# Sums of the experts' rows in three sets without branches, with own buffers; pads and row stores in another order

**Trace summary.** One profiled execution on the slowest core, in us unless ns is written; L12 is line 12 of the kernel. 1 busy time (PEld: TensorE's weight loads), 2 busy tenths in 40 slices (PEclk: granted clock), 3 DMA queues, 4 the chain that ended last, 5 costly groups with the idle time before them and its releaser, 6 DMA issues.

```text
span 786.8 us, 23371 instructions
## 1 busy us (share of the span) xinstructions
PE 700.7 (89%) x4739; PEld 546.4 (69%) x4740; DVE 597.2 (76%) x2815; ACT 591.7 (75%) x1426; POOL 525.5 (67%) x555
## 2 busy tenths in 40 slices
PE   4777799999999999999999999999999987499920
PEld 3766677778777877777877777777777665366610
DVE  6798898888888888888888888888887652166636
ACT  4666788888888888888888888888888754277720
POOL 3045557777777777777777777777777777666630
PEclk9898999999999999999999999999999998799975
DMA  5842333333333333333333333333322222599959
GB/s 142 304 162 65 93 96 109 107 106 110 106 104 107 104 103 106 100 104 102 104 99 103 89 106 93 104 103 107 94 81 80 83 79 82 191 297 300 320 184 360
DMA packets 78751, 104.06 MB, mean 132 GB/s; under 512 B 15856, under 2 KB 52720, under 8 KB 78048
## 3 DMA queue, kind: packets, MB, share of 16 engines
q1 hardware_dynamic: 57072, 59.06, 26.4%
q0 software_dynamic: 17008, 35.90, 13.6%
q10 hardware_dynamic: 4608, 8.39, 2.8%
HBM read 57.97 MB, written 45.32 MB: 131 GB/s over the span
## 4 chain that ended last, share of the span: by engine, by line
PE 62%; POOL 10%; issue 9%; DMA 4%; DVE 2%; SPq 0%; POOLq 0%; ACT 0%; DVEq 0%
PE bH L658 22%; PE bO L669 12%; PE bE L552 10%; PE bXH L650 6%; POOL expert_rows L516 5%; POOL dispatched L502 4%; PE bXH L646 4%; PE bE L568 2%; PE bR L588 2%; DMA al_h2T<-expert_rows 1%; PE bT L540 1%; PE bE L580 1%; DMA xg<-dispatched 1%; DMA sel_lk<-expert_rows 1%; DMA expert_rows<-yo,xg 1%
## 5 line engine op out<-in xcount | busy, mean ns | idle before, releaser
L516 POOL DMA_INDIRECT expert_rows<-yo,xg x271 | 270.4, 998 | 100.4 <-issue 76.3
L502 POOL DMA_INDIRECT dispatched<-hx,slot x256 | 248.2, 969 | 129.7 <-issue 82.9
L658 PE MATMUL bH<-w,xh 128*128 x542 | 280.4, 599 | 0.3 <-issue 0.3
L669 PEld LDWEIGHTS bO<-w3s,xh 128*128 128x128 f32 x1084 | 162.6, 192 | 137.4 <-issue 136.5
L1100 DVE TENSOR_TENSOR hid<-sl,bH 128x256 f32<-128x256 f32 x271 | 112.0, 414 | 98.8 <-ACT sl L770 89.8
L669 PE MATMUL bO<-w3s,xh 128*128 x1084 | 167.6, 278 | 1.9 <-ACT yo L774 1.5
L770 ACT ACTIVATE sl<-bH 128x256 f32<-128x256 f32 x271 | 103.5, 382 | 65.6 <-PE bH L658 62.9
L766 ACT ACTIVATE xh<-bXH 128x384 f32<-128x384 f32 (+1 forms) x274 | 131.9, 481 | 25.8 <-PE bXH L650 18.4
L552 PE MATMUL bE<-sc,hT 128*128 128x128 f32 x1024 | 139.1, 283 | 8.4 <-ACT sc L697 4.0
L552 PEld LDWEIGHTS bE<-sc,hT 128*128 128x128 f32 x1024 | 128.4, 198 | 11.5 <-issue 6.0
L774 ACT ACTIVATE yo<-bO,xg 128x128 f32<-128x128 f32 x271 | 99.5, 367 | 30.2 <-DMA expert_rows<-yo,xg 8.3
(11 more groups left out here) (127 smaller groups left out, 855.2 us busy)
## 6 DMA issues: line engine op xcount, KB each, us to landing
xg<-dispatched SPq DMA_DIRECT2D x271, 65.0 KB
xall<-in_x SPq DMA_DIRECT2D x32, 256.0 KB
adji<-in_adj_t SPq DMA_DIRECT2D x32, 256.0 KB
sc<-expert_rows SPq DMA_DIRECT2D x16, 512.0 KB
out_x<-xall ACTq DMA_DIRECT2D x32, 256.0 KB, 5.0
expert_rows<-yo,xg POOLq DMA_INDIRECT x271
w<-in_w SPq DMA_DIRECT2D x4, 1024.0 KB, 7.1
dispatched<-hx,slot POOLq DMA_INDIRECT x256, 2.3
```

The source lines that it names most:

```text
L502: nc.gpsimd.indirect_dma_start(out=xs[:, :], out_offset=bass.IndirectOffsetOnAxis(ap=slot[b][:, n:n + 1], axis=0), in_=hx[b][:, n * ROW:(n ...
L516: nc.gpsimd.indirect_dma_start(out=y[:, :], out_offset=bass.IndirectOffsetOnAxis(ap=xg[o % RING][:, D:D + 1].bitcast(U32), axis=0), in_=yo ...
L658: nc.tensor.matmul(bH[h_ % 2][:, :], xh[h_ % 2][:, 0:P], w12[:, bass.ds(e * (2 * HID), 2 * HID)], start=True, stop=True).then_inc(s_hp, 1)
L669: last = nc.tensor.matmul(bO[:, 0:D], xh[(c - 1) % 2][:, (1 + h) * P:(2 + h) * P], w3s[:, bass.ds(e * (2 * D) + h * D, D)], start=(h == 0) ...
```

**Old kernel.**

- median of three runs: 788.24 us
- profiled execution, its own time: 788.62 us
- its span: 786.8 us
- mean granted TensorE clock: 0.956
- PE busy: 700.7 us (89%)
- VectorE (DVE) busy: 597.2 us (76%)
- ScalarE (ACT) busy: 591.7 us (75%)
- GpSimd (POOL) busy: 525.5 us (67%)
- 271 scatters of `expert_rows`, mean: 998 ns
- 256 scatters of `dispatched`, mean: 969 ns

**Computes.**

```python
# hn = layernorm(x);  e_k = leaky((hn * a_k) @ hn.T) for k = 0..3, selected by adj == k + 1
x = x + sigmoid(selected) @ hn + bias
h = layernorm(x)
logits = h @ gate_w + gate_b                     # 16 experts
top_probs, top_idx = top_k(softmax(logits), 2)   # then normalised to sum 1
expert_out[e] = (silu(h @ w1[e]) * (h @ w2[e])) @ w3[e]
x = x + sum over the two chosen experts of top_probs * expert_out
```

**Change tried.**

- The sums come in three sets: groups 0 to 10, one every fourth tile from tile 184 on; groups 11 to 22, one every second tile from tile 240 on; groups 23 to 31 behind the loop, loaded once 264 tiles are stored (not all 271).
- No branch stands around them. For each set VectorE works out (`settle`) whether all its rows are stored by then. If not, its loads read a spare block of `expert_rows`, and at the end, if any set was not complete, all 32 sums run once more.
- The sums have ten buffers for loads (four as before, two of their own, four of others that are free by then) and eight for results; `xall` is no longer overwritten, so that a sum can be repeated.
- The pads' transfer stands ahead of the last group's dispatches, no longer behind them.
- Stores of rows from tile 212 on are issued six steps behind the tile, not four.

```diff
+PUT_OFF, OFF_FROM = 2, 212
-EARLY = 20
-COVER = 27
-FIRST_SUM = TPG * (COVER + 1) + TPG
+NEAR, NEAR_COVER, NEAR_STEP = 11, 20, 4
+NEAR_FROM = TPG * (NEAR_COVER + 1) + RING
+EARLY, COVER, FIRST_SUM, SUM_STEP = 23, 27, 240, 2
+STORED = 264
...
-                 ("F", 5), ("CP3", 0), ("SLOT", 2), ("MIX", ALL), ("H1A", -1), ("D0", 2), ("D1", 2), ("D2", 2), ("D3", 2),
-                 ("F", 6), ("LIST", 2), ("MIX", 4), ("T2", 1), ("PADS", 2), ("MIX", 8), ("TANH", 0),
+                 ("F", 5), ("CP3", 0), ("SLOT", 2), ("MIX", ALL), ("PADS", 2), ("H1A", -1), ("D0", 2), ("D1", 2), ("D2", 2), ("D3", 2),
+                 ("F", 6), ("LIST", 2), ("MIX", 4), ("T2", 1), ("MIX", 8), ("TANH", 0),
...
+        LAST_ROWS = (4, 5, 6, 7, 8, 9, 0, 1, 2, 3)
+        def rows_of(i):
+            if i >= GROUPS:
+                return i % 4
+            if i >= EARLY:
+                return LAST_ROWS[i - EARLY]
+            return 4 + i % 2 if i < NEAR else (i - NEAR) % 4
+        def total_of(i):
+            return i % 2 if i < NEAR else (i - NEAR) % 8
+        def sum_at(q):
+            g, off = divmod(q - NEAR_FROM, NEAR_STEP)
+            if not off and 0 <= g < NEAR:
+                return g
+            g, off = divmod(q - FIRST_SUM, SUM_STEP)
+            if not off and 0 <= g < EARLY - NEAR:
+                return g + NEAR
+            return None
+        def put_off(s, c):
+            return PUT_OFF if isinstance(s, int) and tile(s, c) - DEPTH >= OFF_FROM else 0
...
+            def load_y(i):
+                tier = (i >= NEAR) + (i >= EARLY)
+                if i in (0, NEAR, EARLY):
+                    sp.wait_ge(s_known[tier], KNOWN[tier])
+                if i == 0:
+                    sp.wait_ge(s_spare, 16)
+                used = uses(rows_of, i)
+                if used:
+                    sp.wait_ge(s_a2, used[-1] + 1)
+                r, g = rows_of(i), i % GROUPS
+                if i < GROUPS:
+                    g = sp.value_load(source[0:1, g:g + 1], min_val=0, max_val=SPARE)
                 sp.dma_start(yin[r].rearrange("p g c d -> p (g c d)"), y_g[:, bass.ds(g, 1), :].rearrange("p u r -> p (u r)")).then_inc(s_yin[r], 16)
...
-                    with sp.If(held[0] == 1):
-                        if g == 0:
-                            for r in range(YRING):
-                                sp.wait_ge(s_y[r], 16 * (TPG * (COVER + 1) // YRING))
-                        if g >= 4:
-                            sp.wait_ge(s_a2, g - 3)
-                        load_y(g, g % 4)
+                    for r in range(YRING):
+                        sp.wait_ge(s_y[r], 16 * (TPG * (COVER + 1) // YRING))
+                g = sum_at(q)
+                if g is not None:
+                    load_y(g)
...
             for r in range(YRING):
+                sp.wait_ge(s_y[r], 16 * (STORED // YRING))
+            for g in range(EARLY, GROUPS):
+                load_y(g)
+            for r in range(YRING):
                 last = max(t for t in range(TILES) if t % YRING == r)
                 sp.wait_ge(s_y[r], 16 * (last // YRING + 1))
...
+            sp.wait_ge(s_complete, 1)
+            held = sp.value_load(complete[0:1, 0:1], min_val=0, max_val=1)
+            with sp.If(held == 0):
+                for i in range(GROUPS, 2 * GROUPS):
+                    load_y(i)
...
-                if step == "F" and has(s, c - DEPTH):
-                    o = c - DEPTH
+                if step == "F" and has(s, c - DEPTH - put_off(s, c)) and not (put_off(s, c) and tile(s, c) < OFF_FROM + DEPTH + PUT_OFF):
+                    o = c - DEPTH - put_off(s, c)
...
+            def add_up(i):
+                r, k, g = rows_of(i), total_of(i), i % GROUPS
+                dve.wait_ge(s_yin[r], 16 * (len(uses(rows_of, i)) + 1))
                 v.tensor_tensor(yin[r][:, :, 0, :], yin[r][:, :, 0, :], yin[r][:, :, 1, :], ALU.add).then_inc(s_a1, 1)
+                before = uses(total_of, i)
+                if before:
+                    dve.wait_ge(s_out[k], 16 * len(before))
                 xv = xall[:, bass.ds(g * (GB * D), GB * D)].rearrange("p (g d) -> p g d", g=GB)
+                dve.wait_ge(s_a1, i + 1)
+                v.tensor_tensor(total[k], xv, yin[r][:, :, 0, :], ALU.add).then_inc(s_a2, 1)
```

More of the change, by code:

```diff
@@ L19 @@
 XS_ROWS = DUMMY + E * P
-Y_ROWS = 2 * TOKENS + 2 * E * P
+Y_ROWS = 2 * TOKENS + 2 * E * P + 2 * GB * P
+SPARE = (2 * TOKENS + 2 * E * P) // (2 * GB * P)
 ROW = D + 2
@@ L127, in build @@
         over = sb("over", [1, E])
-        early = sb("early", [1, 1], I32)
-        earlyf = sb("earlyf", [1, 1])
+        listed = sb("listed", [1, E])
+        left = sb("left", [1, 3])
+        full_rows = sb("full_rows", [1, 3])
+        complete = sb("complete", [1, 1], I32)
+        source_f = sb("source_f", [1, GROUPS])
+        source = sb("source", [1, GROUPS], I32)
+        own_rows = [sb(f"own_rows{b}", [P, 2 * GB * D]) for b in range(2)]
+        own_sum = [sb(f"own_sum{b}", [P, GB * D]) for b in range(2)]
         tiles = sb("tiles", [1, 2, LIST], I32)
@@ L202, in build @@
         s_apart = sem("waits_taken_apart")
-        s_early = sem("early_sums_decided")
-        s_yin = [sem(f"y_loaded{r}") for r in range(4)]
+        s_known = [sem(f"rows_known{n}") for n in range(3)]
+        s_complete = sem("completeness_known")
+        s_spare = sem("spare_rows_stored")
+        s_yin = [sem(f"y_loaded{r}") for r in range(10)]
         s_a1 = sem("first_sum")
         s_a2 = sem("second_sum")
-        s_out = [sem(f"out_stored{r}") for r in range(4)]
+        s_out = [sem(f"out_stored{r}") for r in range(8)]
         block = ctx.enter_context(nc.Block())
@@ L252, in build @@
                        ("SLOT", 2), ("H2B", 1), ("MIX", 6), ("LIST", 2), ("H1A", -1), ("D0", 2), ("D1", 2), ("D2", 2), ("D3", 2),
-                       ("TANH", 0), ("T2", 1), ("MIX", 8), ("PADS", 2), ("MASK", -1), ("H2T", 1), ("WARM", 10), ("OUT", 0),
+                       ("TANH", 0), ("T2", 1), ("MIX", 8), ("MASK", -1), ("H2T", 1), ("WARM", 10), ("OUT", 0),
                        ("H1B", -1), ("NX", -2), ("MIX", ALL), ("LROW", 2), ("LISTB", 2)]
         AT_START = ("ADJ", "MASK", "H1A", "H1B", "NX", "WARM", "MIX", "F")
-        LAST_S = (TILES - 1 + DEPTH + TLAG) // (2 * TPG)
+        LAST_S = (TILES - 1 + DEPTH + PUT_OFF + TLAG) // (2 * TPG)
         def walk(fn, s, first, last, done):
@@ L264, in walk @@
                         c = TPG * b + back - TLAG
-                        if 2 * TPG * last + c >= 0 and 2 * TPG * first + c < TILES + DEPTH:
+                        if 2 * TPG * last + c >= 0 and 2 * TPG * first + c < TILES + DEPTH + PUT_OFF:
                             fn("F", s, b, c)
@@ L313, in has, with uses @@
             return not isinstance(s, int) or 0 <= 2 * TPG * s + c < TILES
+        KNOWN = (7, 7, 4)
+        LAST_ROWS = (4, 5, 6, 7, 8, 9, 0, 1, 2, 3)
[7 more added lines that the diff above has]
+            return i % 2 if i < NEAR else (i - NEAR) % 8
+        def uses(of, i):
+            return [j for j in range(i) if of(j) == of(i)]
+        def sum_at(q):
[8 more added lines that the diff above has]
+            return PUT_OFF if isinstance(s, int) and tile(s, c) - DEPTH >= OFF_FROM else 0
         def tile(s, c):
@@ L330, in build @@
         scv = sc[:, :, :].rearrange("p k n -> p (k n)")
+        padr = padx[:, :, :].rearrange("p e r -> p (e r)")
         yin = [v_.rearrange("p (g c d) -> p g c d", g=GB, c=2)
-               for v_ in (scv[:, 0:1024], scv[:, 1024:2048], sel_lk[:, :], al_h2T[:, :])]
+               for v_ in (scv[:, 0:1024], scv[:, 1024:2048], sel_lk[:, :], al_h2T[:, :], own_rows[0][:, :], own_rows[1][:, :],
+                          hx[0][:, 0:1024], hx[1][:, 0:1024], padr[:, 0:1024], padr[:, 1024:2048])]
+        total = [v_.rearrange("p (g d) -> p g d", g=GB)
+                 for v_ in (own_sum[0][:, :], own_sum[1][:, :], hN[0][:, :], hN[1][:, :], hT[:, :], pen[:, 0:GB * D],
+                           adji[0][:, 0:GB * D].bitcast(F32), adji[1][:, 0:GB * D].bitcast(F32))]
         hxv = [h[:, :].rearrange("p (c g r) -> p c g r", c=2, r=ROW) for h in hx]
@@ L344, in load_adj @@
                              adj[:, bass.ds(u * GB, GB), :]).then_inc(s_adj[b], 16)
-            held = []
-            y_g = y[0:2 * TOKENS, :].rearrange("(u p r) d -> p u (r d)", p=P, r=2 * GB)
-            def load_y(g, r):
+            y_g = y[:, :].rearrange("(u p r) d -> p u (r d)", p=P, r=2 * GB)
+            def load_y(i):
[10 more added lines that the diff above has]
+                    g = sp.value_load(source[0:1, g:g + 1], min_val=0, max_val=SPARE)
                 sp.dma_start(yin[r].rearrange("p g c d -> p (g c d)"), y_g[:, bass.ds(g, 1), :].rearrange("p u r -> p (u r)")).then_inc(s_yin[r], 16)
@@ L410, in body @@
                         load_weights(u)
+                    if isinstance(s, int) and u == WPARTS:
```

(80 more changed lines are left out.)

**Forecast.** It took VectorE, TensorE and GpSimd as nearly full up to 640 us, then GpSimd's queue and the tail as setting the end. 788 - 24 (gap and tail together) + 5 (early sums) = 769 us, range 760 to 780.

**Effect.** New time over old: 0.9837, so faster.

The changed kernel took 776.39 us (median of four runs, 775.27 to 780.2) against 790.01 us for the kernel before on the same chip (four runs, 787.92 to 792.51). The ratio is 0.9837, 95% interval 0.9801 to 0.9873: 1.6% faster, about 13 us. Its profiled execution took 777.46 us, with a span of 775.7 us.

The account below looks back on a forecast made before the run.

Parts of the forecast that it names:

- the set counts: Strongest way to end slower: one set isn't complete, all 32 sums run again behind the end, 75 us, about 844 us.
- the tail: Behind the last tiles: nine sets, about 21 us plus 1.5 for stores, start at 740, end at 762.5 us.
- the gap: TensorE's stall from 668.8 us: steady pace expected from about 676.6 us instead of 684.3, 7.5 us gained.
- the early sums: Eleven sets where everything is full: 0.42 us each on GpSimd's chain, 4.6 us added; VectorE's 84% becomes 97%.
- results waiting for put-off stores: At the gap, a cost of the new order: results wait for stores put off, until about 672 us.

**Why the prediction was right, and where its terms were off.**

**The main cause.** The change makes the kernel 1.6% faster (776.39 against 790.01 us) because the sums behind the last tile end sooner. From the start of the last tile to the end of the span it took 39.9 us before and 26.7 after, 13.2 us less. With the last nine groups loaded only once all 271 tiles were stored, this stretch took 36.8 us, so the start at 264 tiles is worth 10.1 us. The other 3.1 are three groups fewer behind the loop, less the new question at the end, whether every set was complete: without the question the stretch took 24.5 us, so it costs about 2, and the three groups save about 5. With the early start kept and twelve groups behind the loop the stretch took 32.7 us, so there they save 6.0. By the medians of whole kernels the start at 264 tiles is worth 6.9 us (783.25 against 776.39) and the three groups 3.8 (780.2), among runs that differ by 3 to 6 us within one kernel.

**Right: which side, and through what.** The prediction said 769 us, 760 to 780, from a shorter gap and a shorter tail less a cost for the sums in the full part, and the set counts turned out complete, so nothing ran twice. But it forecast 19 us and 13 were measured. Each term of the sum was off. On the profiled spans 11.1 us were gained: 13.2 in the tail and 5.3 at the gap, less 2.2 for the early sums, 1.7 for slower tiles behind the gap and 3.5 for the clock at the start. The prediction had about 16.5, 7.5 and 4.6 for the first three and nothing for the other two. That the time still lies in the range is in part luck, since the cost of the early sums was put too high by 2.4 us.

**The tail, mis-sized.** It was to start at the landing of the 264th tile and take nine sets of 2.34 us and 1.5 us for the stores beside them, 22.5 us. The 264th store was issued at 747.12 us; with 2.3 us to land, as most dispatches took, it had landed at 749.4, and from there to the end it took 26.3 us. Two of the missing 3.8 us are the question at the end: the last store's issue was followed by 4.5 us, by 2.55 in the kernel before and by 2.7 with the question taken out. The prediction's sum has no term for it, though the new waits and the branch stand in the diff. About 1 us more is the way from the landing to the first load at 750.27, with its looking up of a source row, which was not in the sum. Another 0.7 us comes from the 2.34 us a set: they hold the 2.55 us behind the last store, spread over twelve sets. From the first load to the last store's issue (758.68 to 784.25 us) a set took 2.13 us in the kernel before, and nine of those and 2.55 are 21.7 us, not 21.1. The Trainium skill, "DMA: Bandwidth & Descriptors", section "Anatomy of one DMA — SWDGE (gpsimd) path", puts a fixed cost of about 2.0 us on a transfer issued by GpSimd, most of it the receipt from the memory written to. The trace agrees: the last dispatch of the kernel before, one of those transfers, landed 2.28 us after its issue.

**The gap, partly wrong.** The gap is the time in which TensorE starts no new tile because the last group's rows are still on their way: 668.8 to 679.6 us in the kernel before. The prediction had 7.5 us from three things: pads that no longer hold a load, stores put two steps off, and the sums' wait moved behind. From the store of tile 160 to tile 236, the fifth tile past the gap, 3.1 us were gained, with the early sums' own cost of about 2.2 inside, so 5.3. It named the cost that came, results waiting for put-off stores: TensorE waited 4.44 us for one. It did not see two things. TensorE came out of this wait at half clock (granted 0.50 from 680 to 682 us), so that the next two tiles took 3.2 and 2.2 us, not 1.63, and there was no second wait behind which this was hidden, as in the kernel before. And no gain from the put-off shows: with the pads ahead and the stores not put off, the same stretch took 172.0 us, against 170.1 to 172.2 in four executions with the stores put off, and the kernel 775.6 us. The pads' place does pay, but only with the sums' wait gone: with the new sums, pads behind the dispatches and stores not put off, the stretch took 177.4 us, since the load of the first tile waited for the pads to land. The new order on the kernel before took 178.8 us, longer than the 175.3 of that kernel itself, and 793.17 us in all. There the load of the second tile still waits for 224 stored tiles.

**The early sums, over-priced.** The eleven sums in the full part were put at 4.6 us, 0.42 for each on GpSimd's chain. In four kernels that have them, with the new order, the stretch from tile 160's store to the last dispatch took 155.6 to 157.3 us, against 154.5 for the same order without them: 1.0 to 2.7 us. The way was right: all of it is in GpSimd's own transfers. The 122 indirect transfers of that stretch took 118.6 us in sum without these sums and 119.6 to 121.3 with them, also 1.0 to 2.7 us more, and the time between them stayed at 36.8 to 37.0 us. What was wrong is that each sum costs 0.42. All eight sums from 560 to 640 us in the changed kernel lay over a transfer, and only three of these were drawn out, to 1.26, 1.38 and 1.48 us; the others took 0.97 or 0.98. The Trainium skill, "GPSIMD Engine Reference", section "Specifications", says that GpSimd shares its SBUF interfaces with VectorE and contends with VectorE instructions that have two SBUF inputs, as these additions have. The trace agrees for those three, a store issued at 597.77 beside the additions of 596.82 to 598.31 being one, and not for the other five; why these were spared stays open. VectorE, which the prediction had at 84% and then 97%, was busy 89% from 560 to 600 us; up to 640 us the 84% did not hold even before, where VectorE was busy 24.17 of the last 40 us. It did not hold TensorE up, which was busy 39.56 of the first 40 us, against 39.50.

**Left out: slower tiles after the gap.** From tile 236 to tile 270 the changed kernel took 59.4 us, 1.7 more than before, though it has 12 sums there and not 20. TensorE waited for a tile's load three times there, 1.5 us in sum. In the six kernels with the new sums it did so three to five times, 1.2 to 3.8 us in sum, and the stretch took 58.8 to 62.0 us; in the two with the old sums it never did, and the stretch took 57.7 and 56.5 us. Two of the waits, as the chain of waits has them:

```profile
691.63 0.17 DVE source L1104
...
692.62 0.33 SPq L411
...
693.72 4.70 DMA xg<-dispatched
...
698.56 0.30 PE bXH L702
...
716.57 0.70 DVE hT L1067
...
718.86 4.47 DMA xg<-dispatched
...
723.47 0.30 PE bXH L702
```

The first begins with the check of the second set, which VectorE makes four tiles ahead of its first sum and for which SyncE, which also issues the tiles' loads, waited 4.3 us: tile 241 started at 698.56 us, 2.33 behind tile 240, where 1.63 is the pace. The second begins with an addition of an earlier sum, whose buffer the next sum's load needs; tile 255 started 2.44 us behind tile 254. The check is not the main part: in the other five kernels tile 241 came at the pace, in two of them with the same code and a stretch of 61.2 and 62.0 us. What made the loads late with the new sums and not with the old ones was not tested.

**Left out: the clock at the start.** The profiled execution lost 3.5 us before tile 6, at a granted clock of 0.50 from 92 to 100 us. Kernels that are the same up to the last tile, the one without the question at the end and the one that waits for all stores, ran that stretch at 1.00. So it is not the change's price in this trace. Whether the change makes such a start likelier is open: four of the six profiles with the new sums have it, neither of the two without.

**What to carry to other kernels.**

Work behind the last producer can be shortened by letting it start before the last producer has ended: here seven tiles' head start was worth 10 us of the tail, three of twelve sets moved away 5 to 6. When an order on a saturated queue is changed, look for the next wait that holds the same consumer; here, in one execution each, the new sums alone and the new order alone made the stretch around the gap longer (by 2.1 and 3.5 us), and both together made it 3.1 shorter. A fallback that never runs still has to be asked about, which cost about 2 us behind the last store; whether the question is cheaper where something else is being waited for was not tried.

**What the runs showed of the hardware.**

- A wait for the answer, a read of it from SBUF and a branch, on three engines behind the last store, cost 1.8 to 2.0 us of the span: 4.5 us from the last store's issue to the end, against 2.7 without them and 2.55 in the kernel before.
- Beside the early sums GpSimd's indirect transfers took longer now and then, up to 1.48 us where 0.97 is the rule: 122 of them took 119.6 to 121.3 us in sum in four kernels, and 118.6 without these sums.
- The pads' transfer, one instruction on GpSimd with 16 rows for each partition, held the next load for 4.88 us after its issue (new sums, pads behind the dispatches). On GpSimd it took 0.97 us like its neighbours, but most dispatches landed after 2.3 us.
- Splitting one wait of TensorE into two with two tiles between them did not save the clock. In the kernel before, the granted clock was 0.50 when TensorE came out of its 9.06 us wait at 679.6 us, and 1.00 from 684 us on. With the new order alone it was 0.50 from 674 to 676 us, after a wait of 3.6 us, and again from 682 to 690 us, after one of 6.5.
